# Moving two expert tiles and the order of the loads in a fused attention, gating and mixture-of-experts kernel

## The chip, the cores and the metric

One core of one Trainium2 chip. The metric is device time in microseconds (us) of one launch. Five engines run their own queues in program order and meet at semaphores: TensorE (PE), VectorE (DVE), ScalarE (ACT), GpSimd (POOL) and SyncE (SP), which here only issues transfers.

## The reference, cut to what matters

Input x is 2 x 1024 tokens of width 256. Four residual steps follow each other, all in float32. The change touches the last two:

```python
# step 3: for each token f of a sequence and each of 154 context rows t
h   = tanh(txt_proj[:, None] + feat_proj[:, :, None] + b)      # 1024 x 154 x 256 for each of 2
rho = einsum('bftd,d->bft', h, w[:, 0]) + (1 - q_masks) * -1e30
att = softmax(rho)                                             # over t
txt_h = att @ textual_features
x = x + tanh(g) * (tanh(txt_h @ Wcw + bcw) * features + tanh(txt_h @ Wcb + bcb))
# step 4: 8 experts, the 2 likeliest for each token
probs = softmax(layernorm(x) @ router_w.T); top 2, renormalised
out = sum over experts of cw[:, e] * (gelu(xn @ w1[e].T + b1[e]) @ w2[e].T + b2[e])
x = x + tanh(g) * out
```

Steps 1 and 2 (attention over the context, and a product-key feed-forward layer) come earlier and are not touched.

## The kernel before

The tokens are 16 tiles of 128. The tanh of step 3 is done by "units" of 4 token tiles; a unit has four **rounds**, and a round has 78 **rows**. A row is one ACT instruction (`tanh_rows`, line 670: tanh of a 128 x 512 tile with one bias column) that writes one of 13 slots of `ring`, and two matmuls of PE (`tanh_rows`, line 1742) that read the slot and add to the PSUM tile `pr`. PE takes rows in fours and then raises `h_used`, so ACT can be at most 13 rows ahead. At a round's end DVE copies `pr` to `rho_rows` (`rho_round`, line 1144) and SP stores that in HBM (`rho_round` of SP, line 419); PE's next round waits for the copy. The first three units run beside steps 1 and 2. The last unit (`L`) has four rounds, numbered 0 to 3, and beside them runs step 4 for the tokens that are ready.

Step 4 is routed in three groups of token tiles: group 0 (tiles 0 to 7), group 1 (8 to 11) and group 2 (12 to 15), which needs the last round. The routing of a group is one chain: `rho_turn` (PE), `attend_scores` (DVE), `attend_exp` (ACT), `attend_dots` (DVE), `attend_gates` (ACT), `post` (DVE), `rstd_rows` (POOL), `post_rows` (DVE), `rows4_turn` (PE), `post_rows_t` (DVE), `router` (PE), `route_picks` (DVE), `picks_exp_of` (ACT), `route_gates` (DVE), `ranks` (PE), `route_places` (DVE). Then `scatter_rows` (POOL) writes the token rows to their places in `rows_d` by indirect DMA, and `lay_tiles` (DVE) writes which expert and which places each **expert tile** has. An expert tile is 128 rows of one expert. There are 39: tiles 0 to 8 need group 0, tiles 9 to 16 need group 1, tiles 17 to 38 need group 2 (`STAGES = [9, 17, 39]`).

An expert tile m takes these steps. SP loads 1 MB of weights (`load_w1`, line 449, two buffers) and 128 token rows (`load_rows`, line 457, two buffers). PE turns the rows (`turn_rows`, line 1927), DVE copies them to `row_t` (`take_rows`, lines 1479 to 1482, one buffer), PE multiplies by w1 (`up`, line 1937, 32 matmuls), ACT applies gelu in two halves (`gelu`, line 754), PE multiplies by w2 (`down`, line 1957, 16 matmuls), DVE adds the bias and the gate weight (`take_y`, lines 1493 and 1495), and POOL adds the rows to the output by indirect DMA (`add_rows`, line 574, one after the other). `up` of a tile starts when half of the gelu of the tile before is done. `up_next(m)` is `up(m + 1)` and `turn_rows(m + 2)`; `expert_tile(m)` of PE is `up_next(m)` and `down(m)`.

All orders are written out by hand, one list for each engine. SP's list is a loop over m of `expert_tile(m)`, which waits for `up(m + 1)` and asks for w1 of tile m + 3, then waits for the turn of tile m + 2 and asks for the rows of tile m + 4; after m = 0, 4 and 8 it waits for the end of round 1, 2 or 3 and stores the round (`ROUND_AT`). In PE's list, `up(1)` and tiles 1 and 2 stand inside round 1; in rounds 2 and 3, with m = 4 it - 5 + k for k = 0 to 3,

```python
tanh_rows(L, it, a, a + 8)          # a = 20 * k
up_next(m)
tanh_rows(L, it, a + 8, min(a + 16, ROUND))
down(m)
tanh_rows(L, it, min(a + 16, ROUND), min(a + 20, ROUND))
```

so that tiles 0 to 10 are done before the last round ends, and 11 to 16 lie beside the routing of group 2. ACT's functions need two tables: exp is in one, gelu in another, and tanh is there with both.

Of the kernel before, what the change touches and what calls it, by code (L numbers as in the profile page):

```python
# [20 lines left out]
DC = D // P  # L21
# [31 lines left out]
SLOTS = 8  # L53
VW = 32
# [3 lines left out]
def build(nc, t, out):  # L58

    ctx = ExitStack()  # L60
    with ctx:
# [153 lines left out]
        assert move0 + 2 * RW + 3 * D <= front0 + E * DC * FF  # L215
# [156 lines left out]
        HALF = R // 2  # L372
        ROUND_AT = [0, 4, 8]
        KEEP_AT = 13
# [8 lines left out]
        def _(sp):  # L383
# [67 lines left out]
            def load_rows(m):  # L451
                if m in (0, *STAGES):
                    g = sum(m >= hi for hi in STAGES)
                    sp.wait_ge(tiles_ready, 1 + g)
                    sp.wait_ge(scattered[g], 32 * GROUPS[g][1])
                at = bass.ds(sp.value_load(tile_at_i[:, m:m + 1], min_val=0, max_val=REGION // P - 1) * P, P)
# [16 lines left out]
            load_rows(1)  # L473
            keep_x(1)
            sp.wait_ge(row_turned, 1)
            sp.wait_ge(row_t_ready, 1)
            load_rows(2)
            sp.wait_ge(hid_made, 2)
            load_w1(2)
            sp.wait_ge(row_turned, 2)  # L480
            sp.wait_ge(row_t_ready, 2)
            load_rows(3)
            for m in range(MOE_TILES):
                expert_tile(m)
# [8 lines left out]
        def _(pool):  # L493
# [95 lines left out]
            for m in range(16, MOE_TILES):  # L589
                add_rows(m)  # L590

        @block.scalar
        def _(act):
# [170 lines left out]
            tanh_rows(L, 0, 24, 62)  # L764
            picks_exp_of(0)
            tanh_rows(L, 0, 62, ROUND)
            tanh_rows(L, 1, 0, 10)
            attend_exp(1)
            tanh_rows(L, 1, 10, 22)
# [21 lines left out]
            for m in range(17, MOE_TILES):  # L791
                gelu(m)

        @block.vector
        def _(dve):
# [719 lines left out]
            post_rows(1)  # L1515
            post_rows_t(1)
            take_rows(2)
            take_y(0)
            route_picks(1)
            route_gates(1)  # L1520
            take_rows(3)
            take_y(1)
            route_places(1)
            lay_tiles(1)
            take_rows(4)
            rho_round(L, 1)
            take_y(2)
            for m in range(3, 7):
                take_rows(m + 2)
                take_y(m)  # L1530
            rho_round(L, 2)
            for m in range(7, 11):
                take_rows(m + 2)
                take_y(m)
            rho_round(L, 3)
            m = 11
            take_rows(m + 2)
            take_y(m)
            attend_scores(2)
            take_rows(m + 3)  # L1540
            attend_dots(2)
            take_y(m + 1)
            take_rows(m + 4)
            post(2)
            take_y(m + 2)
            take_rows(m + 5)
            post_rows(2)
            take_y(m + 3)
            post_rows_t(2)
            route_picks(2)  # L1550
            route_gates(2)
            take_y(m + 4)
            route_places(2)
            lay_tiles(2)
            take_y(m + 5)
            take_rows(m + 6)
            take_rows(m + 7)
# [6 lines left out]
        def _(pe):  # L1564
# [364 lines left out]

            def up(m):  # L1930
                pe.wait_ge(row_t_ready, m + 1)
                pe.wait_ge(w1_in[m % 2], m // 2 * 16 + 16)
                for f in range(FC):
                    if f % 4 == 0 and m > 0:
                        pe.wait_ge(hid_ready, m * 2 - 1 + f // 4)
# [12 lines left out]
            def down(m):  # L1948
# [5 lines left out]
                for f in range(FC):  # L1954
                    if f % 4 == 0:
                        pe.wait_ge(hid_ready, m * 2 + f // 4 + 1)
# [9 lines left out]
            tanh_rows(L, 0, 0, 44)  # L1966
            rows4_turn(0)
            tanh_rows(L, 0, 44, 56)
            router(0)
            tanh_rows(L, 0, 56, 64)  # L1970
            ranks(0)
            tanh_rows(L, 0, 64, ROUND)
            tanh_rows(L, 1, 0, 4)
            rho_turn(1)
            tanh_rows(L, 1, 4, 28)
# [4 lines left out]
            tanh_rows(L, 1, 28, 36)  # L1980
            rows4_turn(1)
            tanh_rows(L, 1, 36, 44)
            up_next(0)
            router(1)
            tanh_rows(L, 1, 44, 52)
            down(0)
            ranks(1)
# [88 lines left out]
```

## Time and profile before

| | us |
|---|---|
| median of three runs (lowest to highest) | 1538.11 (1528.79 to 1542.59) |
| the profiled execution, its own time | 1535.25 |
| its span, first to last instruction | 1533.4 |
| TensorE busy (share of the span) | 1239.6 (81%) |
| ScalarE busy | 1035.7 (68%) |
| VectorE busy | 1005.6 (66%) |
| mean granted TensorE clock | 0.899 of full speed |

Times in the trace count from the span's start; what lies around the span is 1.85 us. A "releaser" is what ended an engine's idle time by the semaphores; where it says "issue", no instruction in the profile ended it, and a wait for a transfer can be meant. The granted clock is a share of full speed: 1.0 is 2.4 GHz, 0.5 is 1.2 GHz, and what lies between is a mix of the two in one stretch. The span falls into a part up to about 1009 us (steps 1 and 2 with the first three units, not touched), the last unit's four rounds, the routing of group 2, and the last 22 expert tiles.

### The profile page before, as it was taken

To read this page: it belongs to the slowest core of one execution; us is meant where nothing else is said; L and a number is where in the kernel's file an instruction comes from. 1 tells how busy PE (TensorE), PEld (TensorE's weight loads), DVE (VectorE), ACT (ScalarE), POOL (GpSimd) and SP (SyncE) were. 2 spreads that over 40 slices of the span, in tenths; PEclk is the share of its full clock that TensorE was granted. 3 is DMA by queue.
4 is the path that set the end of the run, shared out by engine and by line. 5 is a ranking of instruction groups with operands and counts; after the bars stand their busy time and mean duration, and the time that the engine had idled before them with its cause. 6 is when DMAs were issued, how large, how long until landed. Compare 5 with 4: busy or idle time off the path is not lost.

```text
span 1533.4 us, 25561 instructions
## 1 busy us (share of the span) xinstructions
PE 1239.6 (81%) x8562; PEld 786.3 (51%) x8562; DVE 1005.6 (66%) x2379; ACT 1035.7 (68%) x1752; POOL 142.1 (9%) x186
## 2 busy tenths in 40 slices
PE   4677687699888888888888887867879785849997
PEld 2456565444544435444434443323446454849996
DVE  3488998889999989999989987765330101521211
ACT  0232332399999889999979999988888791223332
POOL 1000000000000000000000000002230010122222
PEclk8678877799999989999999999888789997979999
DMA  6950000000000000000000000053423313356662
GB/s 232 339 170 1 0 0 0 0 1 3 1 4 3 0 12 3 0 2 2 0 11 1 4 3 1 3 224 113 149 77 97 102 42 111 84 164 177 189 175 66
DMA packets 49507, 98.40 MB, mean 64 GB/s; under 512 B 6920, under 2 KB 39304, under 8 KB 42760
## 3 DMA queue, kind: packets, MB, share of 16 engines
q1 hardware_dynamic: 40680, 88.17, 16.9%
q0 software_dynamic: 7152, 8.53, 3.3%
q8 instruction: 51, 0.84, 0.2%
q10 hardware_dynamic: 1584, 0.53, 0.2%
q14 instruction: 40, 0.33, 0.1%
HBM read 67.74 MB, written 30.28 MB: 64 GB/s over the span
## 4 chain that ended last, share of the span: by engine, by line
DVE 33%; PE 32%; ACT 16%; issue 13%; POOL 2%; DMA 1%; DVEq 1%; ACTq 0%; SPq 0%; POOLq 0%
ACT arena L670 13%; PE pa L1937 9%; PE pf L1957 7%; PE pr L1742 3%; DVE arena L1069 3%; DVE arena L933 2%; DVE arena L1074 2%; DVE arena L1106 2%; PE pa L1681 2%; DVE arena L1095 2%; PE pf L1728 2%; DVE arena L1119 1%; DVE arena L936 1%; POOL rows_d L564 1%; DVE arena L1022 1%
## 5 line engine op out<-in xcount | busy, mean ns | idle before, releaser
L670 ACT ACTIVATE arena<-arena 128x512 f32<-128x512 f32 x1248 | 775.8, 716 | 61.3 <-PE pr L1742 39.6
L1742 PE MATMUL pr<-arena 128*32 128x512 f32 x2496 | 350.7, 647 | 72.4 <-ACT arena L670 66.0
L1937 PE MATMUL pa<-arena 128*128 128x128 f32 x1248 | 163.5, 294 | 38.9 <-issue 26.7
L1742 PEld LDWEIGHTS pr<-arena 128*32 128x32 f32 x2496 | 63.4, 112 | 244.0 <-ACT arena L670 168.8
L1937 PEld LDWEIGHTS pa<-arena 128*128 128x128 f32 x1248 | 160.3, 210 | 53.6 <-issue 50.3
L754 ACT ACTIVATE arena<-pa,arena 128x128 f32<-128x128 f32 x312 | 87.5, 377 | 116.0 <-PE pa L1937 115.5
L1957 PE MATMUL pf<-arena 128*128 x624 | 142.8, 381 | 0.0
L1479 DVE TENSOR_SCALAR arena<-arena 128x1 int32<-128x1 f32 x39 | 6.0, 154 | 207.5 <-PE pf L1927 207.4
L1957 PEld LDWEIGHTS pf<-arena 128*128 128x128 f32 x624 | 115.1, 189 | 24.4 <-issue 9.2
L1493 DVE TENSOR_TENSOR arena<-pf,arena 128x256 f32<-128x256 f32 x39 | 16.6, 425 | 131.5 <-PE pf L1957 128.9
L574 POOL DMA_INDIRECT out<-arena x39 | 60.7, 1558 | 352.8 <-DVE arena L1495 350.2
L608 ACT ACTIVATE arena<-arena 128x1232 f32<-128x1232 f32 x32 | 39.1, 1222 | 54.3 <-DVE arena L936 54.3
L1095 DVE TENSOR_TENSOR arena<-arena,pf 128x2048 f32<-128x2048 f32 x32 | 72.4, 2279 | 0.0
L1082 DVE TENSOR_TENSOR arena<-arena 128x4096 f32<-128x4096 f32 x16 | 70.8, 4425 | 0.6
L1074 DVE TENSOR_TENSOR arena<-arena 128x4096 f32<-128x4096 f32 x16 | 70.7, 4417 | 0.1
L1069 DVE TENSOR_TENSOR arena<-arena 128x4096 f32<-128x4096 f32 x16 | 70.7, 4416 | 0.0
L1687 PEld LDWEIGHTS pf<-arena 128*128 128x128 f32 x512 | 61.4, 199 | 13.7 <-issue 13.3
L1687 PE MATMUL pf<-arena 128*128 128x128 f32 x512 | 63.4, 283 | 0.0
L1720 PE MATMUL pf<-arena 128*128 128x256 f32 x256 | 59.6, 379 | 0.0
L1700 PE MATMUL pf<-arena 128*128 128x512 f32 x128 | 58.9, 602 | 0.8 <-DVE arena L1014 0.8
L1705 PE MATMUL pf<-arena 128*128 128x256 f32 x256 | 58.8, 381 | 0.0
L1106 DVE SCALAR_TENSOR_TENSOR arena<-arena 128x2048 f32<-128x2048 f32 x24 | 53.8, 2282 | 3.4 <-ACT arena L640 3.4
(274 smaller groups left out, 1776.8 us busy)
## 6 DMA issues: line engine op xcount, KB each, us to landing
arena<-in_w SPq DMA_DIRECT2D x47, 1024.0 KB, 12.5
rows_d<-arena SPq DMA_DIRECT2D x1, 17028.0 KB, 61.1
arena<-rows_d SPq DMA_DIRECT2D x39, 132.0 KB
arena<-in_x SPq DMA_DIRECT2D x2, 1024.0 KB, 12.2
rho_d<-arena SPq DMA_DIRECT2D x64, 20.0 KB
arena<-rho_d SPq DMA_DIRECT2D x4, 320.0 KB, 3.4
arena<-in_mask SPq DMA_DIRECT2D x2, 616.0 KB, 9.7
arena<-in_w_up_t SPq DMA_DIRECT2D x1, 1024.0 KB, 9.7
```

What stands on the lines that cost most here:

```text
L574: pool.indirect_dma_start(out=sum_d, out_offset=bass.IndirectOffsetOnAxis(ap=token, axis=0), in_=row_out[m % 2], in_offset=None, compute_o ...
L670: nc.scalar.activation(ring[:, k % RING, :], feat_t[:, u, c, :], ACT.Tanh, bias=col).then_inc(h_ready, 1)
L754: v = nc.scalar.activation(hid_t[m % 2][:, n], hid_acc[:, n], ACT.Gelu_apprx_tanh, bias=bias_up[:, bass.ds(e * FC + f, 1)])
L1069: ffn_link(i, 11, nc.vector.tensor_tensor(b4, sc[:, PH:2 * PH, :].unsqueeze(2).broadcast_to([P, PH, NX, NK]), t16_.unsqueeze(3).broadcast_ ...
L1074: nc.vector.tensor_tensor(b4, b4, e_in[:, :, 16:80].unsqueeze(2).broadcast_to([P, PH, NX, NK]), ALU.mult)
L1082: nc.vector.tensor_tensor(b4, b4, e_in[:, :, 0:16].unsqueeze(3).broadcast_to([P, PH, NX, NK]), ALU.mult)
L1095: nc.vector.tensor_tensor(bh, bh, pf_flat[:, 0:NE].unsqueeze(1).broadcast_to([P, 2, NE]), ALU.mult).then_inc(u_ready, 1)
L1106: v = nc.vector.scalar_tensor_tensor(big1[:, h], big2[:, h], 1.0, big1[:, h], ALU.add, ALU.mult)
L1687: v = mm(pf_flat[:, f * P:(f + 1) * P], w_up[:, k, f * P:(f + 1) * P], f_xn_t[:, k, :], start=k == 0, stop=k == 1)
L1742: v = mm(pr[32 * j:32 * j + 32, :], window[:, c, 31 - r:63 - r], ring[:, kk % RING, :], start=r == 0 and c == 0, stop=last)
L1937: v = mm(hid_acc[:, f * P:(f + 1) * P], w1[m % 2][:, k * FF + f * P:k * FF + (f + 1) * P], row_t[:, k * P:(k + 1) * P], start=k == 0, stop ...
L1957: v = mm(y_acc[m % 2], hid_t[m % 2][:, f * P:(f + 1) * P], w2[:, bass.ds((e * FC + f) * D, D)], start=f == 0, stop=f == FC - 1)
```

## The change

- Tiles 0 to 8 are done before the last tanh round ends, not 0 to 10. Tiles 9 to 16 lie beside the routing of group 2. Round 1 keeps one tile's gelu instead of three, rounds 2 and 3 keep four each.
- In PE's and DVE's lists the routing of group 1 stands before the first expert tile. In the last routing its steps and those of the tiles are interleaved in another order.
- In the last quarter of rounds 2 and 3, PE takes the round's last rows before `down`.
- DVE copies round 0 before `lay_tiles(0)`.
- ACT's gelu stands after row 18k + 14 instead of 18k + 12 in rounds 2 and 3.
- SP's list: the waits of a load stand in the load's own function, with the same numbers. The stores of rounds 1, 2 and 3 keep their places, behind w1 of tiles 3, 7 and 11, while the rounds end two tiles earlier in PE's list than before. w1 of tiles 17 and 18 is asked for ahead of the rows of tile 17, which wait for the scatter of group 2; before, the rows of tile 17 came first. The copy of group 1's x to the output comes behind the rows of tile 3.
- POOL scatters group 1 before the first `add_rows`, and group 2 after `add_rows(12)` instead of `add_rows(15)`.
- `wait_hid` names a wait that stays the same; `bend`, `GELU_C` and `GELU_A` are not used.

```diff
 SP
-            def expert_tile(m):
-                if m + 3 < MOE_TILES:
-                    sp.wait_ge(hid_made, m * 2 + 4)
-                    load_w1(m + 3)
-                if m == KEEP_AT:
-                    keep_x(2)
-                if m + 4 < MOE_TILES:
-                    sp.wait_ge(row_turned, m + 3)
-                    sp.wait_ge(row_t_ready, m + 3)
-                    load_rows(m + 4)
+            def next_w1(m):
+                if m < MOE_TILES:
+                    if m >= 2:
+                        sp.wait_ge(hid_made, m * 2 - 2)
+                    load_w1(m)
...
+            load_rows(2)
+            next_w1(2)
+            load_rows(3)
             keep_x(1)
...
             for m in range(MOE_TILES):
-                expert_tile(m)
+                next_w1(m + 3)
+                if m == STAGES[1] - 4:
+                    keep_x(2)
+                if m == STAGES[1] - 2:
+                    load_rows(m + 2)
+                    load_rows(m + 3)
+                if m + 4 < MOE_TILES and m + 4 not in (STAGES[1], STAGES[1] + 1):
+                    load_rows(m + 4)
                 if m in ROUND_AT:
                     rho_round(UNITS - 1, ROUND_AT.index(m) + 1)
 POOL
             rstd_rows(1)
-            add_rows(0)
-            add_rows(1)
             scatter_rows(1)
-            for m in range(2, 13):
+            for m in range(11):
                 add_rows(m)
             rstd_rows(2)
-            for m in range(13, 16):
-                add_rows(m)
+            add_rows(11)
+            add_rows(12)
             scatter_rows(2)
 ACT
-            tanh_rows(L, 1, 22, 40)
-            gelu(0)
-            tanh_rows(L, 1, 40, 56)
-            picks_exp_of(1)
-            gelu(1)
-            tanh_rows(L, 1, 56, 72)
-            gelu(2)
-            tanh_rows(L, 1, 72, ROUND)
+            tanh_rows(L, 1, 24, 52)
+            picks_exp_of(1)
+            tanh_rows(L, 1, 52, 68)
+            gelu(0)
+            tanh_rows(L, 1, 68, ROUND)
             for it in range(2, IT):
-                tanh_rows(L, it, 0, 12)
+                tanh_rows(L, it, 0, 14)
                 for k in range(4):
-                    gelu(4 * it - 5 + k)
-                    tanh_rows(L, it, 18 * k + 12, min(18 * k + 30, ROUND))
+                    gelu(4 * it - 7 + k)
+                    tanh_rows(L, it, 18 * k + 14, min(18 * k + 32, ROUND))
+            gelu(9)
+            gelu(10)
+            attend_exp(2)
             gelu(11)
-            attend_exp(2)
+            attend_gates(2)
             gelu(12)
-            attend_gates(2)
-            for m in range(13, 17):
-                gelu(m)
+            gelu(13)
             picks_exp_of(2)
 DVE
+            rho_round(L, 0)
             lay_tiles(0)
-            rho_round(L, 0)
             attend_scores(1)
             attend_dots(1)
             post(1)
+            post_rows(1)
+            post_rows_t(1)
+            route_picks(1)
+            route_gates(1)
+            route_places(1)
...
+            take_rows(11)
+            take_y(9)
             attend_scores(2)
+            take_rows(12)
             attend_dots(2)
+            take_y(10)
+            take_rows(13)
             post(2)
+            take_y(11)
+            take_rows(14)
             post_rows(2)
             post_rows_t(2)
+            take_y(12)
+            take_rows(15)
             route_picks(2)
             route_gates(2)
             route_places(2)
+            take_y(13)
+            take_rows(16)
             lay_tiles(2)
+            take_y(14)
+            take_y(15)
+            take_y(16)
+            take_rows(17)
+            take_rows(18)
 PE, rounds 2 and 3
-                    m = 4 * it - 5 + k
+                    m = 4 * it - 7 + k
                     a = 20 * k
                     tanh_rows(L, it, a, a + 8)
                     up_next(m)
                     tanh_rows(L, it, a + 8, min(a + 16, ROUND))
+                    if k == 3:
+                        tanh_rows(L, it, a + 16, ROUND)
                     down(m)
-                    tanh_rows(L, it, min(a + 16, ROUND), min(a + 20, ROUND))
+                    if k < 3:
+                        tanh_rows(L, it, a + 16, a + 20)
 PE, beside the last routing
+            expert_tile(9)
+            rho_turn(2)
+            expert_tile(10)
             expert_tile(11)
-            rho_turn(2)
-            expert_tile(12)
-            expert_tile(13)
+            up_next(12)
+            rows4_turn(2)
+            down(12)
+            router(2)
+            up_next(13)
+            ranks(2)
+            down(13)
             expert_tile(14)
-            rows4_turn(2)
             up(16)
-            router(2)
             down(15)
-            ranks(2)
             down(16)
```

## Rows read from the trace of the kernel before

**Rows 1.** Busy time by stretch: length, each engine's busy time (instructions), granted clock, DMA.
```profile
1009.10:1263.06 253.96, 198.37 (x1263) 112.89 (x1264) 78.97 (x323) 220.55 (x409) 42.76 (x36) 0.85 0.37 121
1272.42:1367.90 95.48, 55.23 (x337) 51.11 (x337) 32.74 (x141) 18.05 (x54) 19.77 (x16) 0.80 0.40 118
1367.90:1533.40 165.50, 155.97 (x1064) 145.91 (x1064) 29.66 (x124) 48.32 (x170) 34.13 (x22) 0.98 0.53 156
```

**Rows 2.** ACT's instructions by line, 1009.1 to 1265.9: busy, mean, idle before, releasers.
```profile
L670 ACT ACTIVATE arena<-arena 128x512 f32<-128x512 f32 x312 | 193.8, 738 | 23.8 <-PE pr L1742 19.4 <-DVE arena L1138 4.4
L754 ACT ACTIVATE arena<-pa,arena 128x128 f32<-128x128 f32 x96 | 26.2, 395 | 0.8 <-PE pa L1937 0.8
L754 ACT ACT_TABLE_LOAD x2 | 2.6, 1283 | 2.3 <-PE pa L1937 1.9 <-issue 0.4
L732 ACT ACTIVATE arena<-arena 128x1280 f32<-128x1280 f32 (+1 forms) x2 | 2.0, 994 | 2.5 <-DVE arena L1315 2.5
L742 ACT ACTIVATE arena<-arena 128x64 f32<-128x64 f32 (+1 forms) x2 | 0.5, 244 | 9.0 <-DVE arena L1384 9.0
```

**Rows 3.** Who waited for whom, 1060 to 1370: us in total, times, longest.
```profile
PE pa L1937 <- issue: 26.7, 4, 10.6
ACT arena L742 <- DVE arena L1384: 5.5, 1, 5.5
```

**Rows 4.** SP's queue in order of time: start, duration, transfers issued.
```profile
1273.18 1.46 SPq L419 DMA_DIRECT2D rho_d<-arena  x4
...
1277.27 0.38 SPq L449 DMA_DIRECT2D arena<-in_w  x1
...
1354.22 0.34 SPq L457 DMA_DIRECT2D arena<-rows_d  x1
1355.42 0.34 SPq L449 DMA_DIRECT2D arena<-in_w  x1
```

**Rows 5.** PE in order of time: start, duration, matmuls merged [idle before].
```profile
1187.93 1.92 PE L1742 MATMUL pr<-arena 128*32 128x512 f32 x16
...
1257.16 1.93 PE L1742 MATMUL pr<-arena 128*32 128x512 f32 x8 [2.78 <-ACT arena L670]
1259.03 5.83 PE L1937 MATMUL pa<-arena 128*128 128x128 f32 x32
...
1271.37 1.05 PE L1742 MATMUL pr<-arena 128*32 128x512 f32 x4
1283.01 5.78 PE L1937 MATMUL pa<-arena 128*128 128x128 f32 x32 [10.59 <-issue]
...
1360.88 6.08 PE L1937 MATMUL pa<-arena 128*128 128x128 f32 x32 [3.44 <-issue]
...
1375.26 3.73 PE L1937 MATMUL pa<-arena 128*128 128x128 f32 x32
...
1379.05 3.63 PE L1957 MATMUL pf<-arena 128*128 x16
1382.52 3.73 PE L1937 MATMUL pa<-arena 128*128 128x128 f32 x32
```

**Rows 6.** DVE alone by stretch, one routing step of group 2 each: length, busy, clock, DMA.
```profile
1293.36:1295.92 2.56, 2.46 (x4) 1.00 0.25 94
1306.22:1310.96 4.74, 4.52 (x9) 1.00 0.74 249
1317.55:1321.92 4.37, 4.11 (x19) 1.00 0.69 231
1333.87:1336.04 2.17, 2.00 (x21) 1.00 0.00 0
1339.10:1341.76 2.66, 2.31 (x17) 1.00 0.00 0
1341.66:1346.76 5.10, 4.49 (x26) 0.84 0.46 105
```

**Rows 7.** DMA issues after 1060 us: how many, median us from issue to landing.
```profile
out<-arena POOLq DMA_INDIRECT x39, 3.8
```

More of the change, by code:

```diff
@@ L53 @@
 SLOTS = 8
+GELU_C = 0.7978845608028654
+GELU_A = 0.044715
 VW = 32
@@ L214, in build @@
         row_t = words(D, move0 + 2 * RW + 2 * D)
-        assert move0 + 2 * RW + 3 * D <= front0 + E * DC * FF
+        bend = words(FF, move0 + 2 * RW + 3 * D)
+        assert move0 + 2 * RW + 3 * D + FF <= front0 + E * DC * FF
         rho_back = [words(2 * UN, feat0 + u * DC * UN).rearrange("p (k n) -> p k n", k=2) for u in range(UNITS)]
@@ L372, in build @@
         HALF = R // 2
+        EARLY = 9
         ROUND_AT = [0, 4, 8]
-        KEEP_AT = 13
         FUSED = [(4, 1, 0, 0, 0, 0), (5, 1, 0, 1, 0, 1), (6, 2, 0, 2, 1, 1), (8, 4, 1, 0, 1, 1), (12, 1, 2, 0, 1, 1),
@@ L579, in _ @@
             rstd_rows(1)
-            add_rows(0)
-            add_rows(1)
             scatter_rows(1)
-            for m in range(2, 13):
+            for m in range(11):
                 add_rows(m)
             rstd_rows(2)
-            for m in range(13, 16):
-                add_rows(m)
+            add_rows(11)
+            add_rows(12)
             scatter_rows(2)
-            for m in range(16, MOE_TILES):
+            for m in range(13, MOE_TILES):
                 add_rows(m)
@@ L1514, in _ @@
             take_rows(1)
-            post_rows(1)
-            post_rows_t(1)
+            lay_tiles(1)
             take_rows(2)
+            rho_round(L, 1)
             take_y(0)
[L1519 to L1528, printed above, removed]
+            for m in range(1, EARLY):
                 take_rows(m + 2)
+                if m == 4:
+                    rho_round(L, 2)
+                if m == 8:
+                    rho_round(L, 3)
                 take_y(m)
[L1531 to L1538, printed above, removed]
+            take_rows(11)
+            take_y(9)
             attend_scores(2)
-            take_rows(m + 3)
+            take_rows(12)
             attend_dots(2)
-            take_y(m + 1)
-            take_rows(m + 4)
+            take_y(10)
+            take_rows(13)
             post(2)
-            take_y(m + 2)
-            take_rows(m + 5)
+            take_y(11)
+            take_rows(14)
             post_rows(2)
-            take_y(m + 3)
             post_rows_t(2)
+            take_y(12)
+            take_rows(15)
             route_picks(2)
             route_gates(2)
-            take_y(m + 4)
             route_places(2)
+            take_y(13)
+            take_rows(16)
             lay_tiles(2)
-            take_y(m + 5)
-            take_rows(m + 6)
-            take_rows(m + 7)
+            take_y(14)
[3 more added lines that the diff above has]
+            take_rows(18)
             for m in range(STAGES[1], MOE_TILES):
@@ L1928, in turn_rows, with wait_hid @@
                 v.then_inc(row_turned, 1)
+            def wait_hid(m, h):
+                pe.wait_ge(hid_ready, m * 2 + h + 1)
             def up(m):
@@ L1934, in up @@
                     if f % 4 == 0 and m > 0:
-                        pe.wait_ge(hid_ready, m * 2 - 1 + f // 4)
+                        wait_hid(m - 1, f // 4)
                     for k in range(DC):
@@ L1965, in _ @@
             rho_turn(0)
-            tanh_rows(L, 0, 0, 44)
+            tanh_rows(L, 0, 0, 48)
             rows4_turn(0)
-            tanh_rows(L, 0, 44, 56)
+            tanh_rows(L, 0, 48, 60)
             router(0)
-            tanh_rows(L, 0, 56, 64)
+            tanh_rows(L, 0, 60, 72)
             ranks(0)
-            tanh_rows(L, 0, 64, ROUND)
+            tanh_rows(L, 0, 72, ROUND)
             tanh_rows(L, 1, 0, 4)
             rho_turn(1)
-            tanh_rows(L, 1, 4, 28)
+            tanh_rows(L, 1, 4, 36)
+            rows4_turn(1)
+            tanh_rows(L, 1, 36, 44)
+            router(1)
+            tanh_rows(L, 1, 44, 52)
+            ranks(1)
+            tanh_rows(L, 1, 52, 60)
             pe.wait_ge(experts_in, 16 * E)
@@ L1979, in _ @@
             turn_rows(1)
-            tanh_rows(L, 1, 28, 36)
-            rows4_turn(1)
-            tanh_rows(L, 1, 36, 44)
+            tanh_rows(L, 1, 60, ROUND)
             up_next(0)
-            router(1)
-            tanh_rows(L, 1, 44, 52)
             down(0)
-            ranks(1)
-            tanh_rows(L, 1, 52, 60)
-            up_next(1)
-            tanh_rows(L, 1, 60, 68)
-            down(1)
-            tanh_rows(L, 1, 68, 72)
-            up_next(2)
-            tanh_rows(L, 1, 72, ROUND)
-            down(2)
             for it in range(2, IT):
                 for k in range(4):
-                    m = 4 * it - 5 + k
+                    m = 4 * it - 7 + k
                     a = 20 * k
```

21 lines of the change are left out of this document (8 added, 13 removed).

## The prediction

> **What bounds the kernel now.** I first read busy time by stretch, to see which engine sets the pace of each part [rows 1]. Up to the end of ACT's last tanh ACT is busy 220.55 of 253.96 us, so ACT paces the four rounds; its 33.4 idle us are what a reorder can win there. From the last tanh matmul at 1272.42 to `up` of tile 18 at 1367.90 no engine is near full: PE works 55.23 of 95.48 us, so a chain of waits sets this part. The last stretch is PE at 155.97 of 165.50 us; nothing of it changes.
>
> Next come ACT's groups with what ended the idle time before them [rows 2]: 19.4 us wait for PE to free a ring slot, 9.0 for routing (`picks_exp_of`, two groups, one of them 5.5 [rows 3]), 2.5 for `attend_exp(1)`, 2.3 at gelu. A tanh row costs 193.8 / 312 = 0.62 us, a tile's gelu 26.2 / 12 = 2.2 us.
>
> Why does PE hold the ring? The waits view shows `up` waiting 26.7 us in four pieces for something without an instruction, 10.6 the longest [rows 3]. SP's queue explains it: the store of round 3 goes out at 1273.18, only then w1 at 1277.27, and the `up` that needs it starts at 1283.01 [rows 4, 5]. SP had stood in the wait for the round's end while that tile's buffer was long free. A load alone thus takes 1283.01 - 1277.27 = 5.7 us. The fourth piece, before 1360.88, is the same in the last routing: SP stood in the scatter's wait, then asked for rows at 1354.22 and w1 at 1355.42.
>
> Last, PE trails ACT: ACT ends its tanh at 1263.06, PE at 1272.42 [rows 1, 5], since a slow `up` (5.83) and a `down` stand before the last two rows.
>
> **The change: four rounds.** Work taken from ACT: two gelus, 4.4 us, and two table loads, one to exp and one back to gelu, since the routing of group 1 no longer lies between gelus: 2 x 1.28 = 2.6, the exp load taken at the gelu load's price [rows 2]. Busy becomes 213.6.
>
> The waits, one by one. Group 0's picks: both `picks_exp_of(0)` and its PE steps move by four rows, so 9.0 - 5.5 = 3.5 us stays. Group 1's 5.5 goes: `router(1)` no longer has expert tiles ahead of it, and its result comes about when ACT reaches row 52. `attend_exp(1)`, now 2.5, gets later, as `lay_tiles(0)` stands between the copy of round 0 and `attend_scores(1)`: at best 0 is added (PE starts round 1 earlier), at most its whole 5.1 [rows 6]; I take 2.3, about the middle, for 4.8. Gelu of tile 0: `up(0)` comes after an idle PE, 6 us as at 1360.88 [rows 5], so ACT waits about 1.0 for the second half; the bounds are 0 and 2.3 [rows 2].
>
> Ring waits: SP stores rounds 1, 2 and 3 behind w1 of tiles 3, 7 and 11. Before, these rounds ended behind `up(3)`, `up(7)` and `up(11)`, so w1 of tiles 4, 8 and 12, needed next, stood behind the store. Now they end behind `up(0)`, `up(5)` and `up(9)`, and what is needed next stands in front of it. So the load waits after the three rounds go. What is late next: after round 1 PE has `up(1)` with its turn (1379.05 - 1375.26 = 3.79) and `down(0)` (1382.52 - 1379.05 = 3.47) [rows 5], then a group of four rows (1.92 / 2, about 1.0), some 9.3 with 1.0 of lag, against 13 rows x 0.62 = 8.1 of ACT: 1.2 wait. In a round's first quarter gelu now follows row 14, so only 7 ring slots (4.3) and half a gelu (1.1) cover `up`, turn and a group (4.8); that just fits with `up` at 3.7, and costs about 1.5 with `up` at 5.83. I take 1.0 for all quarters together; bounds 0 and 9 (about 1.1 in each of eight). Sum of waits: 3.5 + 4.8 + 1.0 + 1.2 + 1.0 = 11.5.
>
> ACT's tanh then ends at 1009.1 + 213.6 + 11.5 = 1234.2. PE's last rows now stand ahead of `down(8)`, so they end 0.5 later, at 1234.7, against 1272.42: **37.7 us** less, of which 28.9 is ACT's and 8.8 the trailing PE. The moved last rows cost nothing: `down` has y buffers and its gelu ready.
>
> **The last routing.** I walk it from PE's last tanh row as zero, at full clock. PE: `down(8)`, `up(10)`, `down(9)` to 10.8. SP stores and reloads the round by about 8 (4.1 to the next issue [rows 4], landing behind it): hidden. `rho_turn` to 11.5. DVE: scores 2.6 [rows 6], ACT's exp to 15.0; `take_rows(12)`, dots 4.7, to 20.9; gate tanh; `take_y(10)` and `take_rows(13)` behind `up(12)`, then `post` 4.4, from 23.4 to 27.8; POOL's power and `take_rows(14)`, which waits for `up(13)`, to 30.7. PE has finished `up(13)` with its turn at 29.9 and waits for `rows4_turn`: 1.6 (bounds 0 and `post`'s 4.4). `down(12)`, `router`, to 37.9, `up(14)` to 41.7. Here a step that "goes first" does not: `take_rows(15)` stands ahead of `route_picks` on DVE and waits for `up(14)`, so picks run 42.5 to 44.6, and `ranks` holds PE 2.9 (bounds 0 and 4.8: the 2.2 and 2.7 of picks and places). Gates and places 2.7 end at 48.8. The scatter then takes what it took: 1354.22 - 1341.76 = 12.5 from places to the rows' load [rows 4, 6], at 61.3, landed by 64. `lay_tiles` follows `take_rows(16)`, behind `up(15)`: 53.2 to 58.3, and w1 of tile 17 lands 5.7 later, at 64.2, no longer behind the rows. PE goes on: `down(13)`, `up(15)`, `down(14)`, `up(16)`, `down(15)`, `down(16)`, to 66.6. POOL's `add_rows(13)` now stands behind eight scatters, to 59.2; two adds of 3.8 each [rows 7] with the issue between free `row_out` for `take_y(16)` at 67.9, ahead of `take_rows(17)`. `up(17)` starts at 69.3, `up(18)` at 73.9. As a check by sums: 8 x 3.79 + 9 x 3.47 = 61.5, the routing's own matmuls 55.23 - 6 x 7.26 - 7 for three `up`s at some 6 us = 4.7, waits 1.6 + 2.9 + 3.2: 73.9. Before it was 95.48: **21.6 us** less. The two added tiles (14.5 of PE) fill idle time. The store of group 1's x and POOL's early scatter wait for nothing on the path.
>
> **Sum.** 1535.25 - 37.7 - 21.6 = 1476.0. I add 2 for one slow `up` (5.83 against 3.73 [rows 5]) on the path: **1478 us**. That execution lies 0.2% below the median, 1538.11, and I give the same number for the median. The three runs differ by 0.9%, so about 1% is what can be told from no change at all.
>
> A second price is weighed. The table load shows 1.28 us [rows 2], and I subtract two. The Trainium skill, "ScalarE: Activation LUTs", What ACT_TABLE_LOAD costs, gives a switch 1.28 plus a drain of 1.38, 2.66 in all. By it the estimated sum would be 2.8 lower; the rows here show the load alone.
>
> **Rivals.** (A) *The late load moves on instead of going*: SP is in order, and some load still stands behind a store or a row wait at each round's end. For it: the list's loop keeps the stores' places. Against: in my walk each `up` has 5 us and more in hand. Price: three waits of about 26.7 / 4 = 6.7 us, and with them part of the trailing, 25 in all: 1503. (B) *The last routing takes as long as before*: its chain hangs on DVE, where five `take_rows` now stand between its steps (three before), each behind an `up`; if each holds its step by an `up` with turn, 3.8, 19 of the 21.6 are gone: 1497. For it: `take_rows(15)`, above. Against: before, PE idled 40 us here, and the walk has the queues in. (C) *Slower than before*: PE's clock. Four tanh rows took 1.93 and an `up` 5.83 where PE had idled only 2.78 us before, against 1.0 and 3.73 elsewhere [rows 5]. In rounds 2 and 3 PE now waits a little in every quarter. If it stayed at 1.2 GHz there, a round's PE work is 78 / 4 x 1.93 + 4 x (5.83 + 0.7 for the turn) + 4 x 3.47 x 5.83 / 3.73 = 85 us, which no ACT hides: 29 more a round, 58 in two, and 8 ups and 9 downs in the last routing add 8 x 2.1 + 9 x 1.9 = 34: 1570. It decides from 60 us, that is, both rounds and any of the last part. The Trainium skill, "TensorE: Matmul & The Clock Gate", A second HAM failure mode, describes such a swing from many short idles without a long one. Against: over the four rounds the granted clock was 0.85 and in the tail 0.98 [rows 1], with the low stretches behind the long waits that go. (D) *The change does not do what it says*: w1 is late because the transfer is slow, not because it is asked for late; then only the two gelus' 4.4 and the loads' 2.6 are won, 1528 to 1535. Against: 5.7 us from issue to use.
>
> **How the numbers follow.** Forecast 0.74, with its own range 1464 to 1492: below, `attend_exp(1)` unmoved and no wait at `rows4_turn` and `ranks` (7) and run spread (7); above, 9 of slow ups and the rest of the bounds. A 0.09, B 0.10, C 0.03, D 0.04. The range reaches to A and B: 1462 to 1505. Faster by over 1% (under 1523): forecast, A, B, 0.93. Within 1%: most of D and a part of C, 0.04. Slower: the rest of C, 0.03.
>
> **What would show it.** In the profile after: ACT's ring wait near 2 us instead of 19.4; no wait of `up` on "issue" over 2 us; no exp table load between two gelus in round 1; last tanh matmul near 1235; `up` of tile 18 some 74 us later; a last stretch of 165.5 unchanged. `attend_exp(1)` waits longer, near 5. It would be wrong if `up` took 5.8 through rounds 2 and 3, or if `ranks` came later than 46 us after the last tanh row.

## The result and the profile after

The changed kernel takes 1481.64 us (median of 4 runs, 1480.0 to 1485.04) against 1538.49 (4 runs, 1528.79 to 1542.59): the ratio over the runs is 0.9647, 95% interval 0.9609 to 0.9685, so 3.5% less (the two medians alone give 0.963). The forecast was 1478, its range 1462 to 1505. The profiled execution took 1480.0 with a span of 1478.2; before it was 1535.25 with 1533.4. Lines of the code have moved by up to six: the tanh is now L671, its matmul L1739, gelu L755, the rows' turn L1924, `ranks` L1916, on SP `load_w1` L452, `load_rows` L463 and the round's store L422; `up` stays L1937 and `down` L1957. In kernels 4, 7 and 8 below most lines stand two further on.

First the same stretches as in [rows 1], cut at the same events: length, busy time of PE, PEld (TensorE's weight loads), DVE, ACT, POOL (instructions), granted clock, DMA share, GB/s.

```profile
1009.10:1231.68 222.58, 179.57 (x1169) 90.58 (x1170) 72.95 (x311) 208.61 (x384) 39.06 (x34) 0.85 0.39 132
1232.97:1312.70 79.73, 70.30 (x452) 63.98 (x452) 36.47 (x155) 24.95 (x75) 22.94 (x18) 0.96 0.51 149
1312.70:1478.20 165.50, 155.97 (x1064) 145.90 (x1064) 29.69 (x124) 48.38 (x170) 34.19 (x22) 0.99 0.52 156
```

The last stretch is 165.50 us in both kernels. The last routing went from 95.48 to 79.73. The first stretch starts at the same time as in [rows 1], but not at the same place in the work: `attend_gates(0)` on ACT comes 5.08 us earlier here, though nothing ahead of it differs. The first line is from before, the second from after:

```profile
1025.07 0.20 ACT L737 ACTIVATE arena<-arena 128x16 f32<-128x16 f32 x1
...
1019.99 0.20 ACT L738 ACTIVATE arena<-arena 128x16 f32<-128x16 f32 x1
```

From there to the last tanh matmul it is 212.98 us against 247.35. So of the 55.2 us that the spans differ by, 34.37 lie in the four rounds, 15.75 in the last routing and 5.08 ahead of the change. In the last routing PE works 15.1 us more (70.30 against 55.23: two tiles more) and idles 30.8 us less (9.4 against 40.3).

ACT's groups from 1009.1 to 1234, as in [rows 2]: busy, mean ns, idle before, releaser.

```profile
L671 ACT ACTIVATE arena<-arena 128x512 f32<-128x512 f32 x305 | 189.2, 732 | 4.6 <-PE pr L1739 4.6
L755 ACT ACTIVATE arena<-pa,arena 128x128 f32<-128x128 f32 x80 | 21.7, 399 | 0.0
L733 ACT ACTIVATE arena<-arena 128x1280 f32<-128x1280 f32 (+1 forms) x2 | 2.0, 994 | 4.9 <-DVE arena L1314 4.9
L755 ACT ACT_TABLE_LOAD x1 | 1.3, 1283 | 2.1 <-PE pa L1937 2.1
L743 ACT ACTIVATE arena<-arena 128x64 f32<-128x64 f32 (+1 forms) x2 | 0.5, 236 | 2.4 <-DVE arena L1383 2.4
```

The ring wait fell from 19.4 to 4.6, the picks' from 9.0 to 2.4, one load of gelu's table is left of two, and `attend_exp(1)` waits 4.9 instead of 2.5. Gelu's work is 4.5 us less.

Who waited for whom from 1060 to 1315, as in [rows 3]: us in total, times, longest.

```profile
PE pa L1937 <- ACT arena L755: 8.8, 6, 3.1
...
DVE arena L1492 <- DMA out<-arena: 5.3, 1, 5.3
...
ACT arena L671 <- PE pr L1739: 4.6, 3, 3.6
...
PE pf L1924 <- DMA arena<-rows_d: 2.8, 1, 2.8
```

The row of `up` waiting on "issue", 26.7 us in [rows 3], is gone; what `up` waits for now is gelu. PE's wait for the rows of tile 17 fell from 15.4 to 2.8; the row before, from the view of [rows 3], was

```profile
PE pf L1927 <- DMA arena<-rows_d: 17.3, 2, 15.4
```

New is one wait of DVE for POOL's store to the output.

SP's queue, as in [rows 4]:

```profile
1216.37 0.34 SPq L452 DMA_DIRECT2D arena<-in_w  x1
...
1229.43 0.34 SPq L452 DMA_DIRECT2D arena<-in_w  x1
...
1233.73 1.46 SPq L422 DMA_DIRECT2D rho_d<-arena  x4
...
1294.73 1.54 SPq L452 DMA_DIRECT2D arena<-in_w  x2
1297.18 10.26 SPq L463 DMA_DIRECT2D arena<-rows_d  x3
```

The w1 that the `up` behind round 3 needs, that of tile 10, left at 1216.37 and that of tile 11 at 1229.43, both ahead of the round's store at 1233.73. The first w1 behind the store, that of tile 12, leaves at 1241.37, and its `up` starts at 1251.59 without a wait. In the last routing two loads of w1 go out ahead of the rows of tile 17 at 1297.18.

PE in order of time, as in [rows 5]: start, duration, matmuls merged, idle before.

```profile
1224.86 3.81 PE L1937 MATMUL pa<-arena 128*128 128x128 f32 x32
...
1230.69 2.28 PE L1739 MATMUL pr<-arena 128*32 128x512 f32 x12 [0.80 <-ACT arena L671]
1232.89 3.74 PE L1957 MATMUL pf<-arena 128*128 x16
...
1243.73 0.72 PE L1891 MATMUL pa<-arena 80*128 80x80 f32 x8
...
1264.30 1.30 PE L1900 MATMUL pa<-arena 128*128 128x128 f32 x8 [1.50 <-DVE arena L1358]
...
1277.95 0.41 PE L1916 MATMUL pa<-arena 128*128 128x32 f32 x2 [2.79 <-DVE arena L1395]
...
1278.97 5.40 PE L1957 MATMUL pf<-arena 128*128 x16 [0.39 <-issue]
...
1304.96 0.44 PE L1924 MATMUL pf<-arena 128*128 128x128 f32 x2 [2.83 <-DMA arena<-rows_d]
1306.36 5.42 PE L1937 MATMUL pa<-arena 128*128 128x128 f32 x32 [0.96 <-DVE arena L1481]
...
1312.70 3.84 PE L1937 MATMUL pa<-arena 128*128 128x128 f32 x32 [0.72 <-DVE arena L1481]
```

PE now ends its tanh 1.3 us behind ACT's last tanh (1232.97 and 1231.68; 9.4 before). In the last routing three waits are left, at `rows4_turn`, at `ranks` and at the turn of tile 17; behind the last two a `down` took 5.40 and an `up` 5.42.

### The profile page after: what moved, and what is told of

Its sections match the earlier page's. It is cut to its first block, busy times and chain, and to the rows that moved or that the text cites. A ratio compares the mean times of both kernels' runs of the same rounds, so it can differ in the third digit from the quotient of the medians.

```text
span 1478.2 us, 25560 instructions
## 1 busy us (share of the span) xinstructions
PE 1227.6 (83%) x8562; PEld 774.2 (52%) x8562; DVE 1006.4 (68%) x2379; ACT 1033.7 (70%) x1750; POOL 141.8 (10%) x186
## 4 chain that ended last, share of the span: by engine, by line
DVE 34%; PE 29%; ACT 19%; issue 12%; POOL 2%; DMA 1%; DVEq 0%; ACTq 0%; SPq 0%; POOLq 0%
ACT arena L671 16%; PE pa L1937 7%; PE pf L1957 7%; DVE arena L1068 3%; PE pr L1739 3%; DVE arena L1073 3%; DVE arena L932 3%; DVE arena L1094 2%; DVE arena L1105 2%; PE pf L1725 2%; DVE arena L1118 2%; PE pa L1678 2%; DVE arena L935 1%; PE pf L1684 1%; DVE arena L1021 1%
## 5 line engine op out<-in xcount | busy, mean ns | idle before, releaser
L671 ACT ACTIVATE arena<-arena 128x512 f32<-128x512 f32 x1248 | 775.6, 715 | 45.3 <-DVE arena L1137 23.9
L1739 PE MATMUL pr<-arena 128*32 128x512 f32 x2496 | 352.9, 653 | 70.3 <-ACT arena L671 65.5
L1739 PEld LDWEIGHTS pr<-arena 128*32 128x32 f32 x2496 | 64.0, 113 | 245.7 <-ACT arena L671 174.4
L755 ACT ACTIVATE arena<-pa,arena 128x128 f32<-128x128 f32 x312 | 87.8, 377 | 138.2 <-PE pa L1937 137.7
L1937 PE MATMUL pa<-arena 128*128 128x128 f32 x1248 | 150.2, 279 | 11.4 <-ACT arena L755 8.8
L1937 PEld LDWEIGHTS pa<-arena 128*128 128x128 f32 x1248 | 147.7, 195 | 22.3 <-issue 17.6
L1957 PE MATMUL pf<-arena 128*128 x624 | 144.1, 383 | 0.6 <-issue 0.6
L1957 PEld LDWEIGHTS pf<-arena 128*128 128x128 f32 x624 | 116.4, 191 | 23.3 <-issue 7.7
L609 ACT ACTIVATE arena<-arena 128x1232 f32<-128x1232 f32 x32 | 39.1, 1223 | 52.9 <-DVE arena L935 52.9
L1684 PEld LDWEIGHTS pf<-arena 128*128 128x128 f32 x512 | 67.2, 215 | 14.3 <-issue 13.9
L1684 PE MATMUL pf<-arena 128*128 128x128 f32 x512 | 69.3, 299 | 0.0
```

The lines of the kernel that those rows point to most:

```text
L671: nc.scalar.activation(ring[:, k % RING, :], feat_t[:, u, c, :], ACT.Tanh, bias=col).then_inc(h_ready, 1)
L755: v = nc.scalar.activation(hid_t[m % 2][:, n], hid_acc[:, n], ACT.Gelu_apprx_tanh, bias=bias_up[:, bass.ds(e * FC + f, 1)])
L1684: v = mm(pf_flat[:, f * P:(f + 1) * P], w_up[:, k, f * P:(f + 1) * P], f_xn_t[:, k, :], start=k == 0, stop=k == 1)
L1739: v = mm(pr[32 * j:32 * j + 32, :], window[:, c, 31 - r:63 - r], ring[:, kk % RING, :], start=r == 0 and c == 0, stop=last)
L1937: v = mm(hid_acc[:, f * P:(f + 1) * P], w1[m % 2][:, k * FF + f * P:k * FF + (f + 1) * P], row_t[:, k * P:(k + 1) * P], start=k == 0, stop ...
L1957: v = mm(y_acc[m % 2], hid_t[m % 2][:, f * P:(f + 1) * P], w2[:, bass.ds((e * FC + f) * D, D)], start=f == 0, stop=f == FC - 1)
```

## The experiments

Two marks serve to compare them: the start of `picks_exp_of(0)` on ACT, up to which the kernels with the order of after run the same program, and the start of `up(18)` on PE, after which 165.5 us remain (165.9 in kernel 2). For kernels with the order of after, `rho_turn(2)` on PE splits the stretch (in the order of before it stands two tiles later). All are from the profiled execution, in us; the median is of 4 or 5 runs. The ratio is to the kernel before, run again beside kernels 1 to 4 (median 1537.07) and 5 to 8 (1536.92).

| kernel | picks | to `rho_turn(2)` | to `up(18)` | sum | median us | ratio (95%) |
|---|---|---|---|---|---|---|
| before | 1052.10 | | | 315.8 | 1538.49 | |
| after | 1048.28 | 195.5 | 69.0 | 264.4 | 1481.64 | 0.9647 (0.9609 to 0.9685) |
| 1 stores later | 1046.49 | | | 288.5 | 1503.82 | 0.9796 (0.9777 to 0.9815) |
| 2 stores earlier | 1053.57 | 206.8 | 70.1 | 276.9 | 1496.38 | 0.9738 (0.9723 to 0.9752) |
| 3 down first | 1051.12 | 196.4 | 71.1 | 267.4 | 1484.46 | 0.9657 (0.9643 to 0.9671) |
| 4 rows first | 1049.67 | 195.3 | 70.9 | 266.3 | 1487.67 | 0.9686 (0.9673 to 0.9699) |
| 5 picks first | 1053.64 | 195.5 | 65.1 | 260.6 | 1480.66 | 0.9635 (0.9614 to 0.9655) |
| 6 scores first | 1053.86 | 191.7 | 68.9 | 260.6 | 1481.43 | 0.9641 (0.9619 to 0.9664) |
| 7 rows 17 first | 1049.42 | 195.4 | 64.3 | 259.7 | 1477.91 | 0.9625 (0.9601 to 0.9649) |
| 8 all | 1049.49 | 191.9 | 59.3 | 251.1 | 1468.93 | 0.9569 (0.9545 to 0.9592) |

Before and kernel 1 reach the picks four rows earlier in ACT's list (row 62, not 66), so their sums may be set against each other, but not against those below. `attend_gates(0)` has the same place in all lists: from there to `up(18)` it is 342.8 us before, 315.2 in kernel 1 and 292.7 in after. How well such a stretch repeats shows where the program is the same: to `rho_turn(2)` after, 4, 5 and 7 took 195.3 to 195.5, and from there to `up(18)` after, 2, 3 and 6 took 68.9 to 71.1.

The theory: most of the gain is that no load that is needed next stands behind a round's store any more; the rest is ACT's saved work, the vanished routing waits and the fuller last routing. The rival: loads are slow in themselves and the gain is in the order of PE and ACT.

**1. Before, with only the stores' places changed.** SP's list holds the store of rounds 1 to 3 behind w1 of the tiles that `ROUND_AT` names, three ahead; one tile later, the load that is needed next stands in front of the store.

```diff
-ROUND_AT = [0, 4, 8]
+ROUND_AT = [1, 5, 9]
```

> The kernel before with one change: SP's stores of rounds 1, 2 and 3 stand one place later in its list, behind w1 of tiles 4, 8 and 12. Queue theory (w1 came late because SP stood at the store): the waits of up on issue fall from 26.7 us to about 3.4 (only the one in the last routing stays), ACT's ring wait falls from 19.4 to 3 to 5 us, and the time falls by 20 to 28 us, to 1510 to 1518 us, since everything behind the last round starts earlier. Rival (the transfer itself is late or slow, or the two moved tiles are what counts): waits stay, time within 5 us of before, 1533 to 1543.

Its waits from 1054 to 1335:

```profile
ACT arena L670 <- PE pr L1742: 4.7, 3, 3.0
PE pa L1937 <- issue: 3.5, 1, 3.5
```

Against [rows 3] and [rows 2] the wait of `up` fell from 26.7 to 3.5 and the ring wait from 19.4 to 4.7. From `attend_gates(0)` on the stretch is 27.6 us shorter (342.8 to 315.2), against 50.1 for the whole change: more than half of the gain is the place of three stores in a list. The rival, slow loads, falls with that. PE's rows show where it was won, from the `up` ahead of the last tanh rows to the last of these and to `up(18)`:

```profile
1237.28 5.47 PE L1937 MATMUL pa<-arena 128*128 128x128 f32 x32
...
1249.26 1.05 PE L1742 MATMUL pr<-arena 128*32 128x512 f32 x4
...
1334.98 3.84 PE L1937 MATMUL pa<-arena 128*128 128x128 f32 x32 [0.72 <-DVE arena L1482]
```

The last tanh matmul ends at 1250.31: the rounds are 16.8 us shorter than before, and the last routing 10.8 (84.7 for 95.5), the size of the late load that stood in it (10.59 in [rows 5]). The time fell further than expected, to 1503.82; of the 33.0 us between the profiled executions 5.3 lie ahead of `attend_gates(0)`.

**2. After, with the stores of rounds 2 and 3 two tiles earlier.** The converse: the late load put back into the new order.

```diff
-ROUND_AT = [0, 4, 8]
+ROUND_AT = [0, 2, 6]
```

> The changed kernel with one change: the stores of rounds 2 and 3 stand two places earlier in SP's list, so that w1 of tiles 6 and 10, needed after those rounds, stands behind the store again. Queue theory: up of tile 10 waits 5 to 7 us on issue after the last round, up of tile 6 about 1 us, and the time grows by 5 to 9 us, to 1487 to 1491. Rival (the order of the store does not matter): no wait, 1480 to 1485.

PE around the end of round 3:

```profile
1250.54 6.30 PE L1937 MATMUL pa<-arena 128*128 128x128 f32 x32 [7.46 <-issue]
```

and SP in the same stretch:

```profile
1240.18 1.46 SPq L422 DMA_DIRECT2D rho_d<-arena  x4
...
1244.12 0.39 SPq L452 DMA_DIRECT2D arena<-in_w  x1
```

The load leaves behind the store, as in [rows 4], and `up` starts 6.4 us after its issue, having idled 7.46. The stretch is 12.5 us longer, where 5 to 9 were expected. The late load at the end of round 3 cost more than its wait: with the `up` behind it, 6.30 instead of 3.73, it comes to 10.0. The store of round 2 left a smaller mark: `up(6)` took 5.44 instead of 3.81, and ACT then waited 2.4 for the ring.

**3. After, with `down` back ahead of the last tanh rows of a round.**

```diff
-                    if k == 3:
-                        tanh_rows(L, it, a + 16, ROUND)
                     down(m)
-                    if k < 3:
-                        tanh_rows(L, it, a + 16, a + 20)
+                    tanh_rows(L, it, min(a + 16, ROUND), min(a + 20, ROUND))
```

> The changed kernel with down put back ahead of the last two tanh rows of rounds 2 and 3. The prediction's theory (PE's trailing behind ACT at the last round's end, 8.8 us, is won by the rows' new place): last tanh matmul about 3.7 us later and the time 3.5 to 9 us longer, 1485 to 1491. Rival (the store and reload of the round lie behind up(10) and down(9) with 3 to 4 us in hand, so the place of the rows wins nothing, and what was won there was the late w1 and the slow up): last tanh matmul 3.7 us later, rho_turn(2) within 0.7 us of where it was after the start of that up, time 1480 to 1486 with no clear change.

```profile
1235.47 3.73 PE L1957 MATMUL pf<-arena 128*128 x16
1239.14 1.05 PE L1739 MATMUL pr<-arena 128*32 128x512 f32 x4
...
1247.49 0.72 PE L1891 MATMUL pa<-arena 80*128 80x80 f32 x8
```

Those are PE's rows at the end of round 3: `down(8)` stands before the last tanh matmuls again, which end at 1240.19, and `rho_turn(2)` starts 7.3 us later. In after `down(8)` stands behind them and `rho_turn(2)` starts 10.8 later. From the picks to `rho_turn(2)` it is 0.9 us longer than after, and the medians differ by 0.2%: moving those rows moves `down` across the mark and wins about 1 us. The other 2.1 us of its longer sum lie behind `rho_turn(2)`, where the program is that of after.

**4. After, with the rows of tiles 17 and 18 asked for ahead of w1 of tile 18.** The load was 7.7 us under way (1297.18 to 1304.9) behind the two w1.

```diff
-                next_w1(m + 3)
+                if m != STAGES[1] - 2:
+                    next_w1(m + 3)
...
                 if m == STAGES[1] - 2:
                     load_rows(m + 2)
                     load_rows(m + 3)
+                    next_w1(m + 3)
```

> The changed kernel with w1 of tile 18 asked for behind the rows of tiles 17 and 18 instead of ahead of them. Theory (the rows of tile 17 and POOL's add of tile 14 landed 7.7 us after their issue because 2 MB of w1 lay ahead of them on the same DMA engines): the rows land within 4 to 5 us of their issue, PE's wait for them falls from 2.8 us to 1 or less, and up of tile 18 starts 2 to 5 us earlier after the last tanh matmul (79.7 us in the changed kernel); time 1476 to 1481. Rival (they waited for the scatter's own end or for HBM): the landing stays near 7 us and the time unchanged, 1480 to 1485.

PE, then POOL:

```profile
1303.18 0.38 PE L1926 MATMUL pf<-arena 128*128 128x128 f32 x2
1308.33 6.68 PE L1939 MATMUL pa<-arena 128*128 128x128 f32 x32 [4.76 <-DVE arena L1483]
```

```profile
1307.54 1.62 POOL L579 DMA_INDIRECT out<-arena  x1 [6.61 <-DMA out<-arena]
```

The turn no longer waits for the rows, but `up(17)` waits 4.76 for `take_rows(17)` (L1483): DVE was in `take_y(16)`, which waits for POOL's store of tile 14 to land. The stretch from `rho_turn(2)` got no shorter (70.9 against 69.0), and the expected 1476 to 1481 us did not come. Two things were late at the same time, and this edit mended one. Why the median also rose by 6 us is open: the profiled execution, 1483.24, was its fastest, and the others have no trace.

**5. After, with `take_rows(15)` behind the picks.**

```diff
-            take_rows(15)
             route_picks(2)
             route_gates(2)
+            take_rows(15)
             route_places(2)
```

> The changed kernel with take_rows(15) behind route_picks(2) and route_gates(2) on DVE instead of ahead of them. Theory (take_rows(15), waiting for up(14), is what makes PE wait 2.8 us for ranks and then run down(13) at the low clock, 5.4 us): the wait at ranks falls under 0.6 us, down(13) takes 3.7 us, and the stretch from rho_turn(2) to up of tile 18 falls from 69.0 to 64 to 67 us; time 1477 to 1481. Rival (the end of the scatter and of POOL's adds sets the start of up(17), and they move little): the wait goes but the stretch stays within 1.5 us of 69.

```profile
1280.42 0.39 PE L1917 MATMUL pa<-arena 128*128 128x32 f32 x2
1280.64 3.72 PE L1957 MATMUL pf<-arena 128*128 x16
...
1307.40 5.87 PE L1937 MATMUL pa<-arena 128*128 128x128 f32 x32 [3.70 <-DVE arena L1481]
```

PE doesn't wait at `ranks`, `down(13)` runs 3.72 instead of 5.40, and POOL, which waits for the places, starts its first `add_rows` 45.1 us after `rho_turn(2)` (1294.24) instead of 48.9: the stretch is 3.9 us shorter, although `up(17)` still waits. The time alone, 1480.66, does not tell it from after: this execution reached the picks 5.4 us later.

**6. After, with `lay_tiles(0)` behind `attend_scores(1)`.**

```diff
-            lay_tiles(0)
             attend_scores(1)
+            lay_tiles(0)
```

> The changed kernel with lay_tiles(0) behind attend_scores(1) on DVE instead of ahead of it. Theory (lay_tiles(0), 5 us of DVE, is what makes ACT wait 4.9 us at attend_exp(1), and ACT paces the round): that wait falls under 1 us, attend_gates(1) may wait 1 to 2 us, since attend_dots(1) starts behind lay_tiles(0), and the stretch from group 0's picks exp to rho_turn(2) falls from 195.5 to 191 to 194 us. Rival (the wait is made up elsewhere, at the gates, at gelu(0) or in the ring): the stretch stays at 195 to 196.

ACT's groups from 1015 to 1237:

```profile
L733 ACT ACTIVATE arena<-arena 128x1280 f32<-128x1280 f32 (+1 forms) x2 | 2.0, 996 | 1.6 <-DVE arena L1314 1.6
L755 ACT ACT_TABLE_LOAD x1 | 1.3, 1283 | 0.6 <-PE pa L1937 0.6
```

`attend_exp(1)` waits 1.6 instead of 4.9 (under 1 was expected), gelu 0.6 instead of 2.1, behind an `up(0)` of 3.84 instead of 5.26, and the rounds are 3.8 us shorter. Again the picks came late in this execution (1053.86), and the median is that of after.

**7. Both late things mended.** Edit 4, and DVE takes the rows of tile 17 before it waits for the store.

```diff
-            take_y(16)
             take_rows(17)
+            take_y(16)
             take_rows(18)
```

> The changed kernel with w1 of tile 18 behind the rows of tiles 17 and 18 on SP (as in the run before) and take_rows(17) ahead of take_y(16) on DVE. Theory (two late arrivals, the rows of tile 17 and POOL's add of tile 14, both behind w1 of tiles 17 and 18, set the start of up(17); mending the first alone showed the second, 4.8 us of PE's wait for take_rows(17) behind take_y(16)): PE waits under 1.5 us in all before up(17), up(17) takes 3.8 instead of 5.4 us, and the stretch from rho_turn(2) to up of tile 18 falls from 69.0 to 63.5 to 66 us; time 1476 to 1481. Rival (the PE wait moves on to down(17), whose y buffer or gate row waits for take_y(16), or to w1 of tile 18): the stretch or the first tiles behind it stay as late as in the changed kernel.

```profile
1303.25 0.38 PE L1926 MATMUL pf<-arena 128*128 128x128 f32 x2
1304.35 3.84 PE L1939 MATMUL pa<-arena 128*128 128x128 f32 x32 [0.72 <-DVE arena L1483]
```

`up(17)` now follows its turn after 0.72 us and runs 3.84; the stretch is 4.7 us shorter than after, where edit 4 alone won nothing.

**8. Edits 4, 5, 6 and 7, and `down(0)` behind the first eight tanh rows of round 2.**

```diff
             up_next(0)
-            down(0)
...
                     tanh_rows(L, it, a, a + 8)
+                    if m == 1:
+                        down(0)
```

> The changed kernel with the edits of the three runs before it together, and with down(0) behind the first eight tanh rows of round 2 on PE, so that ACT's ring wait of 3.6 us at the start of round 2 goes. If the waits are separate: 2.5 from picks, 2 to 4 from scores, 3 to 5 from the rows of tile 17, 2.5 from the ring, 10 to 14 in all, 1468 to 1472 us. If they cover each other (the scatter's end takes over as the bound of the last routing): 5 to 8 in all, 1474 to 1478.

The windows from the picks to `rho_turn(2)` and from there to `up(18)`:

```profile
1049.49:1241.34 191.85, 162.56 (x1077) 91.89 (x1073) 52.37 (x255) 177.72 (x340) 38.75 (x34) 0.90 0.35 107
1241.34:1300.63 59.29, 55.62 (x387) 51.31 (x385) 34.31 (x148) 20.77 (x62) 19.14 (x16) 1.00 0.59 177
```

In the last routing PE is busy 55.62 of 59.29 us at a granted clock of 1.00. The sum is 13.3 us below after, and the median, 1468.93, is 0.9% below that of after: the best of these kernels. The move of `down(0)` won nothing: with it the rounds take 191.9, with edit 6 alone 191.7. ACT's ring wait at the start of round 2 only fell in two, 1.9 and 2.2, where edit 6 alone has 3.9.

## Why the prediction was right

The time came out 3.6 us above the forecast (1481.64 against 1478). By the profiled executions the two parts gave 50.1 us (34.37 and 15.75) where 37.7 + 21.6 = 59.3 were predicted, less 2 for a slow `up`. That the total came so near is luck for some 5 us: by that much this execution was ahead before the change begins.

**The rounds, 37.7 predicted, 34.4 measured.** The queue theory is shown by kernels 1 and 2: place the store later and the waits go, place it earlier and they return. Term by term, ACT's waits:

| wait | predicted | after |
|---|---|---|
| picks of group 0 (group 1's gone) | 3.5 | 2.4 |
| `attend_exp(1)` | 4.8 | 4.9 |
| gelu of tile 0 | 1.0 | 2.1 |
| ring | 1.2 + 1.0 | 4.6 |
| sum | 11.5 | 14.0 |

The ring term was too small: 3.6 of the 4.6 is one wait at the start of round 2, for `up(1)` and `down(0)`, where 1.2 was taken. In part that was the clock: the last rows of round 1 ran at a granted clock of 0.50 (1113.87 to 1117.43), and `up(1)` took 4.35; in kernel 4, where it took 3.84, this wait is 1.9. The quarters of rounds 2 and 3 that I gave 1.0 cost two waits of 0.5. PE's trail behind ACT is 1.3, not 0.5. Those 2.5 and 0.8 are the 3.3 us that are missing.

**The 8.8 of trailing** (8.1 measured) had nearly the right size and a mixed cause. I laid it to the place of the last rows; kernel 3, which trails by 5.6, shows that the place only carries `down(8)` over the mark, where my walk of the last routing paid it again, and wins about 1 us. What was really won there is the step from 9.4 to 5.6; the slow `up` of 5.83 is 2.0 of it. That `up` was slow without a late load: in kernel 1, which has none there, it takes 5.47, behind a wait of PE of 2.8 for ACT's rows. In after that wait is 0.55 and the `up` 3.81; gelu stands there after row 68 instead of 66, so it no longer keeps PE's last rows ahead of the `up` waiting. No kernel undid that alone.

**The last routing, 21.6 predicted, 15.8 measured.** This is the term that was mis-sized. From PE's last tanh matmul, the walk held at first: `rho_turn` at 10.8 (10.8 said), `rows4_turn` at 31.3 with a wait of 1.5 (1.6 said), `ranks` at 45.0 behind a wait of 2.8 (2.9 said), POOL's `add_rows(13)` at 59.7 (59.2). (The walk's 48.8 for the places holds some 1.5 for the gates that it does not name; they ended at 49.2.) Then came two things that the walk hadn't. `down(13)`, behind the wait at `ranks`, ran 5.40 instead of 3.73, which put PE back by 1.7, but not the end, as PE waited for the rows of tile 17 anyway. And the step "two adds of 3.8 each" was wrong in its second add, as the chain that ended last shows (start, duration, what):

```profile
1292.65 3.83 DMA out<-arena
...
1297.32 7.42 DMA out<-arena
...
1304.95 0.44 DVE arena L1492
```

The first store took 3.83, the median of [rows 7], the second 7.42: two w1 of 1 MB each had been issued at 1294.73 and 1295.94, and the rows of tile 17, issued at 1297.18, landed only at about 1304.9 as well, where I had 2.5 to 3. So `up(17)` started at 73.4 instead of 69.3, and ran 5.42 instead of 3.8: `up(18)` at 79.7 instead of 73.9. Kernel 4 cleared the rows alone and won nothing, kernel 7 the rows and DVE's wait and won 4.7. For the two w1 as what holds the store back speaks kernel 5: there they go out at 1294.58, and the slow store is the first, issued at 1294.24 (6.14 us of idle behind it on POOL, 3.00 behind the second). No kernel sent these stores without a w1 near, so this cause is not shown. Of the 15.8, 10.8 came with the stores alone (kernel 1): that is the late w1 behind round 3, which the walk does not price apart from the new order.

**The rivals.** (A) did not happen; kernel 2 gives its price, 12.5 us for two stores that stand too early, about the 6.7 that I took for each late load, though the one behind round 3 alone cost 10.0. (B) was right in kind at one place only: `take_rows(15)` held `ranks`, and kernel 5 shows that this cost 3.9 us, by holding the places and so POOL's stores. (C) did not happen: `up` took 3.81 through rounds 2 and 3, with up to 3.1 us of idle ahead, and the granted clock from 1128.50 to 1232.97 was 1.00. In the last routing, though, single waits of some 3 us were followed by slow work. The Trainium skill, "TensorE: Matmul & The Clock Gate", A second HAM failure mode, describes a swing from many short idles. In rounds 2 and 3 no row shows it. (D) fell with kernel 1.

The table load shows 1.28 us again, and the gelu behind it starts 0.01 us after its end (1105.48 and 1106.77). The Trainium skill, "ScalarE: Activation LUTs", What ACT_TABLE_LOAD costs, adds a drain of 1.38; no row here shows one.

**What stays open.** Beyond kernel 1's 27.6 us, the change won another 22.5 (315.2 to 292.7), 17.6 in the rounds and 4.9 in the last routing. Two gelus (4.4), two table loads (2.6) and the wait for group 1's picks (5.5 in [rows 3], still 5.4 in kernel 1) account for 12.5 of the 17.6 by the rows, and the trailing, 8.1 in kernel 1 and 1.3 in after, covers the rest. As part of the trailing is `down(8)` carried into the last routing, the fuller order there won more than the 4.9 that shows. None of these was undone by itself, so that split is argued, not shown.

## What to carry to other kernels

On a queue that works in order, each step has two costs: its own time, and what stands behind its wait; look for the transfer that is needed next and put it ahead of the wait, which was worth more than half of this change here, in one line. When a wait is removed, look for what arrives at the same moment by another queue: removing one of two late arrivals won nothing, removing both 4.7 us. Compare stretches between events that both kernels share, since a few us of difference elsewhere hide an edit worth 4.

## What was not expected of the hardware

Up to `attend_gates(0)` all kernels run the same program, and it took from 1019.8 to 1025.6 us in the ten profiled executions, a spread of 5.8 us (0.4% of the time). It is there long before the change: one ACT instruction of step 1 (L608 before, L609 after) starts at 319.76 before and at 313.77 after. TensorE's granted clock goes with it: from 100 to 380 us it was 0.84 in the four executions that came latest to `attend_gates(0)` (before, 2, 5 and 6), 0.87 in the two earliest (after and 1), and 0.85 or 0.86 in the others. What sets this clock, and whether it belongs to the execution or to the kernel, is open, as each kernel has one trace.

In after the clock fell behind single short waits in the last routing but not in rounds 2 and 3. PE by stretch, around `ranks`: length, busy time (instructions), granted clock, DMA share, GB/s.

```profile
1264.30:1277.95 13.65, 10.61 (x75) 1.00 0.45 115
1277.95:1284.37 6.42, 6.03 (x22) 0.73 0.74 248
1284.37:1302.13 17.76, 17.76 (x114) 1.00 0.56 176
```

The wait was 2.79 us; the stretch behind it ran at a mean of 0.73 (between the levels 1.2 and 2.4 GHz), then the clock was back at 1.00 after one `down`. In round 3 a wait of 3.10 us left the next `up` at 3.81. What tells the two apart, the traces don't show.
